# Pairs of blocks in the linear attention, three loads issued earlier, and head shares stored tile by tile

**Profiler page.** One profiled execution on the slowest core, in us unless ns is written; L12 is line 12 of the kernel. 1 busy time (PEld: TensorE's weight loads), 2 busy tenths in 40 slices (PEclk: granted clock), 3 DMA queues, 4 the chain that ended last, 5 costly groups with the idle time before them and its releaser, 6 DMA issues. The chain is left out here.

```text
span 3243.0 us, 61653 instructions
## 1 busy us (share of the span) xinstructions
PE 2801.7 (86%) x22364; PEld 1974.2 (61%) x22364; DVE 2135.0 (66%) x5280; ACT 1184.9 (37%) x2390; POOL 1030.6 (32%) x1325
## 2 busy tenths in 40 slices
PE   7588497889998989999995799798887888899998
PEld 5366365547886746666884576436785566455555
DVE  3177465248996665555775795698665566588885
ACT  3233132315554422223663464104300133555554
POOL 1167453100002400001553453375202543234441
PEclk9899799899999989999997899799897589899999
DMA  1100000000002043332001000200394000000000
GB/s 47 52 2 2 29 2 2 1 4 1 0 0 83 3 96 97 98 99 84 2 2 73 7 7 2 61 0 1 97 230 95 0 38 2 1 1 1 1 1 14
DMA packets 46351, 108.36 MB, mean 33 GB/s; under 512 B 5632, under 2 KB 10256, under 8 KB 44048
## 3 DMA queue, kind: packets, MB, share of 16 engines
q1 hardware_dynamic: 46096, 104.93, 11.5%
HBM read 99.13 MB, written 5.78 MB: 32 GB/s over the span
## 5 line engine op out<-in xcount | busy, mean ns | idle before, releaser
L3057 POOL TENSOR_TENSOR L3f_spots<-L3f_spots,L3f_value 128x256 bf16<-128x256 bf16 x256 | 168.5, 694 | 262.4 <-DVE L3f_spots L3215 262.4
L3169 ACT ACTIVATE L3f_expd<-L3f_A,L3f_offset 128x512 f32<-128x512 f32 x256 | 161.9, 683 | 135.6 <-PE L3f_A L3077 135.6
L3233 DVE SCALAR_TENSOR_TENSOR L3f_gated<-L3f_B,L3f_expd 128x1024 f32<-128x1024 f32 x128 | 156.6, 1224 | 67.3 <-ACT L3f_expd L3169 58.0
L2139 DVE TENSOR_TENSOR L1f_h<-L1f_gate,L1f_up_ps 128x512 f32<-128x512 f32 x132 | 90.8, 688 | 134.3 <-ACT L1f_gate L2044 115.6
L2012 PEld LDWEIGHTS L1f_y<-weights,L1f_h 128*128 128x128 f32 x1056 | 138.3, 193 | 62.8 <-issue 56.4
L2044 ACT ACTIVATE L1f_gate<-L1f_gate_ps 128x512 f32<-128x512 f32 x132 | 78.8, 597 | 242.6 <-PE L1f_gate_ps L1998 242.5
L2730 PE MATMUL L2f_out_y<-weights,L2f_out_h 128*128 128x128 f32 x1024 | 131.1, 284 | 27.3 <-DVE L2f_out_h L2716 26.7
L3077 PE MATMUL L3f_A<-weights,L3f_simsT 64*128 64x512 f32 x512 | 146.1, 646 | 6.1 <-ACT L3f_expd L3169 6.1
L2730 PEld LDWEIGHTS L2f_out_y<-weights,L2f_out_h 128*128 128x128 f32 x1024 | 121.3, 194 | 37.3 <-DVE L2f_out_h L2716 36.8
L2012 PE MATMUL L1f_y<-weights,L1f_h 128*128 128x128 f32 x1056 | 138.9, 277 | 4.1 <-DVE L1f_h L2150 4.1
L3097 PE MATMUL L3f_W<-ident,L3f_gated 128*128 128x128 f32 x1024 | 141.0, 281 | 1.2 <-DVE L3f_gated L3233 1.2
(11 more groups left out here) (672 smaller groups left out, 7286.4 us busy)
## 6 DMA issues: line engine op xcount, KB each, us to landing
L1f_share<-shares SPq DMA_DIRECT2D x128, 256.0 KB, 3.5
L2f_out_share<-head_shares SPq DMA_DIRECT2D x128, 256.0 KB, 8.1
weights<-in_w_L_ffn SPq DMA_DIRECT2D x1, 6432.0 KB, 17.9
weights<-in_w_L_ffn SPq DMA_DIRECT2D x1, 4644.0 KB, 13.9
head_shares<-L2f_values_turnedw SPq DMA_DIRECT2D x16, 256.0 KB, 5.1
weights<-in_w_L_ffn SPq DMA_DIRECT2D x1, 2837.0 KB, 9.9
weights<-in_w_L_attn SPq DMA_DIRECT2D x1, 2244.5 KB, 8.2
weights<-in_w_L_attn SPq DMA_DIRECT2D x1, 2112.0 KB, 8.5
```

What stands on the lines that cost most here:

```text
L2139: v.tensor_tensor(h[:, n % RING, :], gate[:, n % SRING, :], Up[n % 2][:, :], ALU.mult).then_inc(product_ready, 1)
L3057: nc.gpsimd.tensor_tensor(spots[:, g, :, :], spots[:, g, :, :], value[:, g, :].unsqueeze(1).to_broadcast([P, nk, K]), ALU.mult).then_inc(s ...
L3169: nc.scalar.activation(expd[:, p % 2, i, :], A[:, i, :], ACT.Exp, bias=offset[:, b % 2, h:h + 1]).then_inc(exp_ready, 1)
L3233: v.scalar_tensor_tensor(gated[:, p % 2, :, :], B[:, :, :], K + 0.5, expd[:, p % 2, :, :], ALU.is_gt, ALU.mult).then_inc(gated_ready, 1)
```

**Old kernel.**

| what | us |
|---|---|
| median of the runs | 3242.36 |
| the profiled execution, its time and its span | 3244.76, 3243.0 |
| TensorE busy, VectorE busy | 2801.7, 2135.0 |
| mean granted TensorE clock, as a share of full speed | 0.924 |
| `ctxT` load: issued at, issue to landing | 5.43, 6.7 |
| mask load: issue to landing | 9.2 |
| context tokens: issue to landing | 15.6 |
| `head_shares` store, 16 issues: the median to landing | 5.1 |
| tiles of shares, 128 issues: the median to landing | 8.1 |
| VectorE `L2f_out_h`: first and last start | 2317.5, 2467.8 |
| TensorE on `L2f_out_y` (L2730): busy | 131.1 |
| GpSimd power on `L3a_length` (L2788), 16 times: mean of one | 2.944 |

**Task.**

```python
def _L2_ffn_ref(x, w_q, w_k, w_gate, value_experts, output_experts):
    ...
    gates = jax.nn.sigmoid((x @ w_gate).reshape(b, n, HEADS, EXPERTS).transpose(0, 2, 1, 3))
    sel = jnp.argmax(gates, axis=-1)
    gm = jax.nn.one_hot(sel, EXPERTS, dtype=x.dtype) * gates          # the head shares: 8 heads x 8 experts
    values = jnp.einsum('bhne,ehdk,bnd->bhnk', gm, value_experts, x)
    ...
    out = jnp.einsum('bhij,bhjk->bhik', attn, values)
    out = jnp.einsum('bhne,ehkd,bhnk->bhnd', gm, output_experts, out)
    return out.sum(axis=1)

def _L3_attn_ref(x, Wq, bq, Wk, bk, Wv, bv, Wo, bo, gamma, beta):    # 16 heads of 8
    q, k, v = (_split_heads(x @ W + b) for W, b in ((Wq, bq), (Wk, bk), (Wv, bv)))
    q = jax.nn.elu(q) + 1.0
    k = jax.nn.elu(k) + 1.0
    k = k / jnp.sqrt(jnp.sum(k * k, axis=-1, keepdims=True) + EPS)
    scores = jnp.einsum('bhqd,bhkd->bhqk', q, k)
    attn = jnp.einsum('bhqk,bhkd->bhqd', scores, v)
    out = attn.transpose(0, 2, 1, 3).reshape(b, s, d) @ Wo + bo
    y = x + out
    mu = jnp.mean(y, axis=-1, keepdims=True)
    var = jnp.mean(jnp.square(y - mu), axis=-1, keepdims=True)
    return (y - mu) / jnp.sqrt(var + EPS) * gamma + beta

x = x + _L3_attn_ref(_layernorm(x, axis=-1), ...)
```

**Patch.** Loads: `ctxT`, the mask and the context tokens go to their own semaphore. The first two are issued in stage 0 behind the weights of stage 1 and waited for at the start of stage 1, the third is issued in stage 6 and waited for in stage 7. The mask and the tokens lie in spare columns of the weight buffers.

Head shares: the same 512 rows, but laid out so that the sixteen 2 KB pieces of a tile lie side by side (32 KB); the store writes 2 KB pieces in place of 8 KB rows.

Linear attention: eight steps of two blocks; biases go into elementwise operations in place of products with a row of ones; elu(t) + 1 is taken as max(min(exp(t), 1), t + 1); beta is added to x and the output bias to z ahead of the loop.

```diff
@@ expert_values
-                    sp.dma_start(bass.AP(tensor=scratch.tensor, offset=scratch.offset + (8 * k + i) * NB * P,
-                                         ap=[[16 * NB * P, 32], [1, NB * P]]),
-                                 turnedw[32 * k:32 * k + 32, :]).then_inc(stored, 16)
+                    sp.dma_start(bass.AP(tensor=scratch.tensor, offset=scratch.offset + (8 * k + i) * 512,
+                                         ap=[[64 * 512, 32], [16 * 512, 4], [1, 512]]),
+                                 turnedw[32 * k:32 * k + 32, :].rearrange("p (t j) -> p t j", j=512)).then_inc(stored, 16)
@@ paired_experts
-                             bass.AP(tensor=scratch.tensor, offset=scratch.offset + c * 16 * NB * P + grp * 512,
-                                     ap=[[NB * P, 16], [0, 8], [1, 512]])
+                             bass.AP(tensor=scratch.tensor, offset=scratch.offset + (c * GROUPS + grp) * 16 * 512,
+                                     ap=[[512, 16], [0, 8], [1, 512]])
@@ linear_attention: TensorE, and VectorE cut to the order of its operations
+            for n in steps:                      # range(-2, N + 4), N = 8 pairs
+                if inside(n - 1):
+                    pe.wait_ge(kn_ready, n)
+                    wait(pe, kv_ready, n - 1)
+                    for g in range(G):
+                        last = nc.tensor.matmul(KV[:, part(g)], kn[:, (n - 1) % 2, g, :], uv[:, (n - 1) % 2, g, P:2 * P],
+                                                start=True, stop=True)
+                    last.then_inc(kv_full, 1)
+                if inside(n + 2):
+                    projections(n + 2)           # one product of 256 columns for q, two for k and v
+                if inside(n - 1):
+                    pe.wait_ge(kv_ready, n)
...
+                    last.then_inc(att_full, 1)   # two products into A
+                    pe.wait_ge(att_ready, n)
...
+                    last.then_inc(y_full, 1)     # two products into Y
...
+            for n in steps:                      # VectorE
+                if inside(n - 1):                # kn(n-1), waits root_ready
...
+                if inside(n + 1):                # uv(n+1)
...
+                if inside(n - 1):                # kv(n-1), waits kv_full
...
+                if inside(n + 1):                # q, k, k2 of n+1
...
+                if inside(n - 1):                # y(n-1)
+                    b, r = n - 1, (n - 1) % 4
+                    dve.wait_ge(y_full, b + 1)
...
+                if inside(n + 1):                # sums of k2, length(n+1)
...
+                if inside(n - 1):                # statistics of y(n-1)
...
+                if inside(n - 3):                # normalization of n-3, added to x
@@ begin
-                        sp.dma_start(ctxT[:, :], io["ctxT"]).then_inc(basics_landed, 16)
-                        sp.wait_ge(basics_landed, 16 * (len(basics) + 1))
+                        sp.wait_ge(basics_landed, 16 * len(basics))
                     if stage + 1 < len(STAGES):
                         fetch(stage + 1)
+                    if stage == 0:
+                        sp.dma_start(ctxT[:, :], io["ctxT"]).then_inc(early_landed, 16)
+                        sp.dma_start(raw_mask, io["mask"].partition_broadcast(P)).then_inc(early_landed, 16)
+                    if stage == 6:
+                        sp.dma_start(ctx_tokens, io["ctx"]).then_inc(early_landed, 16)
...
```

More of the change, by code:

```diff
@@ L114, in bank, with normed @@
         return (shift - (NB // 2) * every) % 2
-def normed(nc, layer, x, outT, consts, kinds=(("ln", LN_EPS),), z_out=None, gain=None, shift=None):
+def normed(nc, layer, x, outT, consts, kinds=(("ln", LN_EPS),), z_out=None, z_add=None, gain=None, shift=None):
     GB = 4
@@ L173, in body @@
                     for k in range(2):
-                        nc.vector.tensor_copy(z_out[:, bass.ds((n0 + k) * GB, GB), :], z[0][:, k, :, :])
+                        to = z_out[:, bass.ds((n0 + k) * GB, GB), :]
+                        if z_add is None:
+                            nc.vector.tensor_copy(to, z[0][:, k, :, :])
+                        else:
+                            nc.vector.tensor_tensor(to, z[0][:, k, :, :], z_add.unsqueeze(1).to_broadcast([P, GB, P]),
+                                                    ALU.add)
             body(0)
@@ L1794, in relative_bias, with key_mask @@
         m.clear()
-def key_mask(nc, layer, raw, gone, mask):
+def key_mask(nc, layer, raw, gone):
     with ExitStack() as ctx:
         m = Names(nc, ctx, layer)
-        landed = m.sem("landed")
         block_ctx = ExitStack()
         block = block_ctx.enter_context(nc.Block())
-        @block.sync
-        def _(sp):
-            sp.dma_start(raw[:, :], mask.partition_broadcast(P)).then_inc(landed, 16)
         @block.vector
         def _(dve):
-            dve.wait_ge(landed, 16)
-            nc.vector.tensor_scalar(gone[:, :], raw[:, :], 1e9, -1e9, ALU.mult, ALU.add)
+            nc.vector.tensor_scalar(gone[:, :], raw, 1e9, -1e9, ALU.mult, ALU.add)
         block_ctx.close()
@@ L2738, in linear_attention @@
 def linear_attention(nc, layer, aT, z, x, w, consts, eps=1e-6):
[L2742 to L2747, removed]
+    HEADS, DIM, G = 16, 8, 2
+    N, W = NB // G, G * P
     with ExitStack() as ctx:
         m = Names(nc, ctx, layer)
[L2750 to L2769, removed]
@@ new lines, in linear_attention @@
+        bq1, bkv1 = m.sb("bq1", [P, 1]), m.sb("bkv1", [P, 2 * P])
+        minus_one = m.sb("minus_one", [P, 1])
+        uq, eq, q = m.sb("uq", [P, 2, W]), m.sb("eq", [P, 2, W]), m.sb("q", [P, 2, W])
+        uv = m.sb("uv", [P, 2, G, 2 * P])
+        ek, k, k2, kn = (m.sb(n, [P, 2, G, P]) for n in ("ek", "k", "k2", "kn"))
+        length = m.sb("length", [P, 2, G * HEADS])
+        kv = m.sb("kv", [P, 2, G, P])
+        attT = m.sb("attT", [P, 2, W])
+        y = m.sb("y", [P, 4, G, P])
+        stats, mv, spread = m.sb("stats", [P, 4, G, 6]), m.sb("mv", [P, 4, G, 2]), m.sb("spread", [P, 4, G])
@@ new lines, in linear_attention @@
+        n1 = m.sb("n1", [P, 2, G, P])
+        QT = [m.ps(f"QT{i}") for i in range(2)]
+        UV = [m.ps(f"UV{i}") for i in range(2)]
+        KV, A = m.ps("KV"), m.ps("A")
+        Y = [m.ps(f"Y{i}") for i in range(2)]
+        names = ("bias_ready shifted q_full uv_full eq_ready uq_ready uv_ready ek_ready q_ready k_ready k2_ready "
+                 "total_ready length_ready root_ready kn_ready kv_full kv_ready att_full att_ready y_full y_ready "
+                 "stats_ready mv_ready spread_ready rstd_ready n1_ready n2_ready").split()
@@ L2770, in linear_attention, with inside @@
+        (bias_ready, shifted, q_full, uv_full, eq_ready, uq_ready, uv_ready, ek_ready, q_ready, k_ready, k2_ready,
+         total_ready, length_ready, root_ready, kn_ready, kv_full, kv_ready, att_full, att_ready, y_full, y_ready,
+         stats_ready, mv_ready, spread_ready, rstd_ready, n1_ready, n2_ready) = (m.sem(n) for n in names)
         block_ctx = ExitStack()
         block = block_ctx.enter_context(nc.Block())
+        steps = range(-2, N + 4)
+        def inside(n):
+            return 0 <= n < N
@@ L2773, in _, with part, split @@
+        def part(i):
+            return slice(i * P, (i + 1) * P)
+        def split(bank, width=P):
+            return bank[:, 0:G * width].rearrange("p (g d) -> p g d", d=width)
         @block.gpsimd
         def _(pool):
[L2775 to L2783, removed]
-                                            ALU.pow).then_inc(rstd_ready, 1)
[L2785 to L2789, removed]
@@ L2791, in _ @@
-            skewed(pool, per, OUT, step)
+            for i in range(4):
+                nc.gpsimd.tensor_tensor(x[:, 4 * i:4 * i + 4, :], x[:, 4 * i:4 * i + 4, :],
+                                        w["beta"].unsqueeze(1).to_broadcast([P, 4, P]), ALU.add).then_inc(shifted, 1)
+            for n in steps:
+                if inside(n):
+                    pool.wait_ge(length_ready, n + 1)
+                    nc.gpsimd.tensor_tensor(length[:, n % 2, :], length[:, n % 2, :], consts["mhalf"][:, 0:G * HEADS],
+                                            ALU.pow).then_inc(root_ready, 1)
+                if inside(n - 2):
+                    pool.wait_ge(spread_ready, n - 1)
+                    nc.gpsimd.tensor_tensor(spread[:, (n - 2) % 4, :], spread[:, (n - 2) % 4, :], consts["mhalf"][:, 0:G],
+                                            ALU.pow).then_inc(rstd_ready, 1)
@@ L2793, in _ @@
         @block.tensor
         def _(pe):
[L2795 to L2825, removed]
@@ L2827, in _, with projections @@
-            skewed(pe, per, OUT, step)
+            def projections(n):
+                src = aT[:, n * W:(n + 1) * W]
+                wait(pe, uq_ready, n - 1)
+                nc.tensor.matmul(QT[n % 2][:, 0:W], w["q"], src, start=True, stop=True).then_inc(q_full, 1)
+                wait(pe, uv_ready, n - 1)
+                for g in range(G):
```

(176 more changed lines are left out.)

36 lines of the change are left out of this document (2 added, 34 removed).

**Effect.** Run time went down by 2.7%.

The kernel takes 3154.42 us (median; 3152.05 to 3159.94), 3242.44 us before: a ratio of 0.9728, with a 95% interval from 0.9711 to 0.9745, or 88 us less. The forecast was 3192 us, its range ended at 3166 us.

What follows compares the result with a forecast made beforehand. Stages run one after the other, so terms add: loads 29 us, linear attention 18 (TensorE products plus VectorE's tail), head shares 3 (bound by transfers and TensorE). The sum, 50 us, gives 3192 us, range 3166 to 3208.

Steps and rivals of the forecast that it cites:

- Faster: Whole kernel: the change makes it faster, chance 0.95, against same 0.02 and slower 0.03.
- that DRAM access had little to give the shares: Head shares: with packet size and number unchanged, only faster DRAM access can help; chance 35 in 100, 3 us on average.
- the price of a product in the new loop: Linear attention: a pair of passes over 128 columns costs 0.79 us, over 256 columns 1.22 us.
- The loads: First loads, mask and context tokens: about 3, 9.2 and 17 us leave the path, together 29 us.
- The shares: Stage of the head shares: transfers at 0.96 of their engines and 230 GB/s; 3 us gained on average.
- a floor under the 153.9 us of the stage: Head shares: TensorE's own 131.1 us bound the stage's 153 us from below.
- The linear attention: Two-block steps: nearly 13 us a step where two blocks took 14.3; 16 us gained, counted as 18.
- the tail that was forecast: Linear attention: VectorE's operations after Y, up to kn, are not hidden by products and add 4.3 us a step.
- the 45 that the prediction had for a clock that rises: Linear attention: should the clock rise from half, the gain would be near 45 us; 18 was counted.
- the 105 that were forecast: Linear attention: 105 us in all, filling and draining about 17 us included, from about 120 us at half clock.
- The way to slower: Head shares: reads from one 32 KB stretch interfere, 0.4 us more a tile, 51 us back, about 3243 us; slower 0.03.

**Why the prediction was wrong.**

The main causes, by parts of the change put into the kernel before one at a time: the linear attention in steps of two blocks gives 40.0 us, the distance of the shares in DRAM 28.3 us, the earlier loads 23.5 us; together 91.8, and 88.0 when all are made. The prediction had 18, 3 and 29. Faster was right, the size was wrong in two terms, and in each a step failed: that DRAM access had little to give the shares, and the price of a product in the new loop.

**The loads: right.** Taking the last of the first loads, the mask and the context tokens off the path was forecast at 3 + 9 + 17 us. The work behind them started 2.5, 9.1 and 16.0 us earlier, and the loads alone gave 23.5 us (18.8 to 29.5), an interval that holds the 29.

**The shares: a term sized at 3 us that measured 28.** The prediction saw that the transfers paced the stage (engines at 0.96 of their time, 230 GB/s, VectorE waiting for tiles). It then reasoned that packets of equal size and number leave only a faster DRAM access to gain from, gave that 35 chances in 100 and a small gain, and took the 131.1 us in which TensorE counted as busy for a floor under the 153.9 us of the stage. Both steps failed. With the layout alone the kernel took 3214.3 us in place of 3242.6. Then the rows were left whole and set 10 KB apart in place of 8 KB: 3213.8 us, the same gain without bringing the pieces together. So the sixteen pieces of a tile, 8 KB from each other, were slow to read for their distance. The floor was none either: the same products counted as 118.85 us of TensorE in a stage of 120.4 us with the layout alone, and as 126.3 of 128.6 us with the whole change, so part of the 131.1 us was the slow arrival of tiles. At its fastest TensorE got through 92 matmuls in 10 us, which would make 111 us of the stage's 1024 (an estimate); with the rows 10 KB apart, and in most of the stage with the whole change, it got through 80 to 87 at the same full clock, and the transfers still set the pace.

The times of the single packets show how the distance hurt. The 2 KB packets of the stage took 0.136 us in the mean before, and 0.119 to 0.130 us in the three traces with another distance, not much less. But the slowest hundredth of them lay above 0.53 us in each of the five traces with 8 KB, and above 0.15 to 0.16 us in the three others. VectorE waits for all of a tile, and a tile took up to 10.7 us from issue to landing before, and up to 7.9 to 9.2 us in the three others. The engines were busy for 0.91 of the stage, at 216 GB/s; in the three others the profile has them at 1.02 to 1.03, at 255 to 275 GB/s.

The Trainium skill has this for much larger distances ("DMA: Bandwidth & Descriptors", Latency and other measured facts): copies with rows at large powers of two from each other run at a fraction of their rate, a few KB of padding brings it back, and it marks its mechanism, shared memory channels, as inferred. This case agrees in kind, at 8 KB: 216 GB/s over the stage, and 255 with 2 KB of padding; what in the DRAM does it, no run here shows. The trace before held a hint: the same 256 KB tiles of the first routed stage, read from two rows each, ran at 95 GB/s with engines at 0.35, 271 GB/s if they were full, against 240 here (230 at 0.96).

**The linear attention: the mechanism was right, the price of the products was not.** The step of two blocks was forecast at nearly 13 us: 8.4 us of products, for six calls of 128 columns at 0.79 us and three of 256 at 1.22, and 4.3 us in which VectorE alone holds the ring, the chain of steps from one pair of blocks to the next. One step of the timeline after, where kn are the normalized keys, KV their product with the values, A the attention and Y the output product:

```profile
2474.86 0.42 DVE L2862 TENSOR_TENSOR L3a_kn<-L3a_k,L3a_length 128x256 f32<-128x256 f32 x1
...
2475.34 1.22 PE L2812 MATMUL L3a_KV<-L3a_uv,L3a_kn 128*128 128x128 f32 x4 [3.69 <-DVE L3a_kn L2862]
...
2476.35 1.06 PE L2800 MATMUL L3a_QT<-zT,weights 128*128 128x256 f32 x2
...
2477.20 1.91 PE L2803 MATMUL L3a_UV<-weights,zT 128*128 128x256 f32 x4
...
2478.91 1.06 PE L2822 MATMUL L3a_A<-L3a_q,L3a_kv 128*128 128x128 f32 x4
...
2480.43 0.71 PE L2828 MATMUL L3a_Y<-weights,L3a_attT 128*128 128x128 f32 x4 [0.46 <-ACT L3a_attT L2848]
...
2484.83 1.22 PE L2812 MATMUL L3a_KV<-L3a_uv,L3a_kn 128*128 128x128 f32 x4 [3.69 <-DVE L3a_kn L2862]
```

The wait of 3.69 us behind Y is the tail that was forecast (2.2 to 3.7 us over the steps). But from KV to the end of Y it takes 5.80 us (2475.34 to 2481.14), the copy between A and Y included, where the forecast had 8.4 without it. The prices of 0.79 and 1.22 us are how long a call counts as busy in the old loop, between products with a row of ones that add the biases. There the calls start 0.72 to 0.73 us apart with 128 columns, and 1.15 us apart with 256, with no idle time between them. The weights of a call (PEld is the weight load) start to load only as its product starts:

```profile
2523.75 0.50 PEld L2801 LDWEIGHTS L3a_Y<-weights,ones 1*128 1x128 f32 x2 [0.23 <-issue]
2523.75 0.79 PE L2801 MATMUL L3a_Y<-weights,ones 1*128 1x128 f32 x2
...
2524.47 0.50 PEld L2814 LDWEIGHTS L3a_KV<-L3a_v,L3a_kn 128*128 128x128 f32 x2 [0.22 <-issue]
2524.47 0.80 PE L2814 MATMUL L3a_KV<-L3a_v,L3a_kn 128*128 128x128 f32 x2
```

With only the products with a row of ones left out of the old loop (and the biases with them), the others follow each other 0.42 us apart with 128 columns and 0.86 with 256, at the same half clock, and their weights load some 0.2 us ahead:

```profile
2565.54 0.63 PE L2819 MATMUL L3a_Q<-L3a_src,weights 128*128 128x128 f32 x2
...
2565.76 0.55 PEld L2820 LDWEIGHTS L3a_Q<-weights,L3a_src 128*128 128x128 f32 x2
2565.96 1.06 PE L2820 MATMUL L3a_Q<-weights,L3a_src 128*128 128x256 f32 x2
...
2566.82 0.63 PE L2800 MATMUL L3a_Y<-weights,L3a_attT 128*128 128x128 f32 x2
```

The new loop has no such products either. At these prices six and three calls are 5.1 us (an estimate), not 8.4.

Besides, the clock rose between its two levels in part of the steps, 0.64 of full speed on average where it was 0.50: Y took 0.71 us here and 1.23 us in the last steps at 0.50. Added up over the steps, the calls of the ring that ran at the higher level saved some 4 us (an estimate: Y 0.4 to 0.5 us in each of five steps, KV and A 0.5 us once each). The measured 40 us is near the 45 that the prediction had for a clock that rises, but the clock is only a tenth of it: that nearness is luck. Over the loop the steps took 8.6 us on average (the first KV at 2450.84, the eighth at 2511.27, seven steps), and the loop with its ends 82.8 us in place of the 105 that were forecast (by its own terms, five steps of 12.7 us, three of 9.0 and 17 for the ends, the forecast comes to 108).

Which part of the new loop gives it: taking only the three bias products out of the old loop gave 16.3 us, and the new loop with one block to a step 18.8 us, against 40.0 us with two. So somewhat under half comes from taking the products with a row of ones off TensorE, which bounded the old loop at half clock (it idled 0.80 of 7.21 us in a block), and 21 us from two blocks sharing one trip round the ring, since neither loop gets below 6 us for a trip with a single block: the trip costs 6.15 us with one block and 8.6 us with two. Two blocks to a step with the bias products kept were not run.

**The way to slower** (reads from one 32 KB stretch in each other's way) did not occur: with the pieces side by side the kernel took 3214.3 us, with whole rows 10 KB apart 3213.8 us.

**What to carry to other kernels.**

When a stage waits for transfers at full engines, look at the distance between the pieces that one transfer reads, not only at their size: here 2 KB pieces 8 KB apart cost 28 us over 128 tiles of 256 KB, and 2 KB of padding between the rows was worth as much as a new layout. Price a product by how far apart the calls start in the company it will keep, not by the time it counts as busy: 0.72 us beside products with a row of ones, 0.42 without them. Nor is an engine's busy time a floor when it waits for its input in between: 131.1 us became 118.85 here. In a ring of several engines, what sets the time is the trip, so taking work off one engine pays only until the next part of the ring binds (1.06 of 3.1 us here), and two units to a trip cost far less than two trips.

**What the runs showed of the hardware.**

- A spacing of only 8 KB between pieces read by one transfer already slows it: tiles landed in 8.1 us (median) at 8 KB, 6.4 us at 2 KB and 7.3 us at 10 KB. It shows in the slowest packets far more than in the mean: the slowest hundredth lay above 0.53 us at 8 KB, and above 0.15 to 0.16 us at the other two.
- Around a float32 product with a single row of ones as an operand the weights of the next call did not load ahead: calls of 128 columns started 0.72 us apart at half clock, and 0.42 us apart once those products were gone.
- On GpSimd the power took 2.94 us for 128x16 and 5.43 us for 128x32, so pairs of blocks save next to nothing there (5.43 in place of 5.88); the new loop hides it by computing it a step ahead.
- The granted clock in the linear attention was 0.50, the lower of its two levels (1.2 GHz), throughout with one block at a time, before and in the new loop, and 0.64 on average with two. It stood at 0.92 in the 5 us behind the first three steps' projections, which had kept TensorE busy from 2438.82 to 2444.70 us.
